# A non-local layer and a graph layer on one core: a shared PSUM bank, a second row bank, operand copies on ScalarE, and a scale chain in steps

### What is the reference?

```python
# layer 0, x: 8 images, 64 channels, 4096 positions
f = einsum('bcn,bcm->bnm', theta_x, phi_x)
y = einsum('bnm,bcm->bcn', softmax(f), g_x)
f1 = einsum('bcn,ck->bnk', phi_x, mb)
y1 = einsum('bnk,ck->bcn', softmax(f1 * 32 ** -0.5), mb)
x = conv1x1(y, W_w, W_b) + x + conv1x1(y1, Wz1_w, Wz1_b)
# layer 1 (the graph layer)
f = einsum('bic,bcj->bij', x^T, x)
out = einsum('bij,bjc->bic', softmax(f), x^T @ weight)^T + x
```

### Which lines change?

turn_ps also takes the projection to the output and the values of layer 0, so proj_ps goes. Its bank becomes a third row bank: layer 0 keeps one (two where it runs alone), layer 1 always has two. Turns that used turn_ps now wait for the projection's reader. The copies of the layer 1 operands (64x512, q1a and q1b) move from VectorE, 16-bit to 16-bit, to ScalarE, float32 with a scale to 16-bit. The first four layer 1 rows of the next image move into the end of graph_last, and the rest of the fill's rows, operands and values are spread over the steps of graph_fill anew. The chain that computes an image's scales on VectorE is cut into five parts and the bias, each placed behind a different step; its arithmetic is the same.

```diff
@@ -81,6 +81,13 @@
     ROW_AT = {}
     for row in range(32):
         ROW_AT.setdefault(13 * row // 16, []).append(row)
+    ROW1_AT = {}
+    for row in range(PER, 32):
+        ROW1_AT.setdefault(13 * (row - PER) // 14, []).append(row)
+    TILE1 = [13 * (PER * tile - PER) // 14 for tile in range(8)]
+    X1_HI_AT = {max(TILE1[tile] - 6, 0): tile for tile in range(2, 8)}
+    X1_LO_AT = {TILE1[tile] - 3: tile for tile in range(2, 8)}
+    VALUES1_AT = {TILE1[tile] + 2 if tile else 0: tile for tile in range(8)}
     GRAPH_FIRST = {29: 0, 30: 1, 32: 2, 33: 3}
 
     def group_no(b, g):
@@ -190,13 +197,12 @@
 
         SC1, INV1, FACTOR1, LOGIT1, LIFT1 = (slice(0, 2), slice(2, 4), slice(4, 5), slice(5, 6), slice(6, 7))
 
-        row_ps = psum("row_ps", [P, 2, GROUP], F32)
+        row_ps = psum("row_ps", [P, 3, GROUP], F32)
         col_ps = psum("col_ps", [P, 2, GROUP], F32)
         acc_ps = [psum(f"acc_ps_{n}", [P, GROUP], F32) for n in range(2)]
         turn_ps = psum("turn_ps", [P, GROUP], F32)
-        proj_ps = psum("proj_ps", [P, GROUP], F32)
-
-        theta_ps, phi_ps, v0_ps = col_ps[:, 0, :], acc_ps[0], proj_ps
+
+        theta_ps, phi_ps, v0_ps = col_ps[:, 0, :], acc_ps[0], turn_ps
         v1_ps = acc_ps[1]
 
         weights_loaded = sem("weights_loaded")
@@ -272,7 +278,9 @@
 
         def row_bank_of(layer, i, two):
 
-            return row_ps[:, (layer + i) % 2 if two else layer, :]
+            if layer == 1:
+                return row_ps[:, 1 + i % 2, :]
+            return row_ps[:, i % 2 if two else 0, :]
 
         def col_bank_of(layer, c, two):
 
@@ -339,7 +347,7 @@
                 if layer == 1 and kt == 0 and i == 0:
                     pe.wait_ge(q1b_cleared, group_no(b, g) + 1)
                     pe.sem_inc(y_seen, 1)
-                pe.wait_ge(row_free[layer], tile0(b, layer, g) + kt * PER + i + (1 if two else 2))
+                pe.wait_ge(row_free[layer], tile0(b, layer, g) + kt * PER + i + (1 if two or layer == 1 else 2))
                 ps = row_bank_of(layer, i, two)
                 queries = bass.ds(g * GROUP + i * P, P)
                 keys = bass.ds(kt * GROUP, GROUP)
@@ -492,7 +500,7 @@
 
                 pe.wait_ge(yt_free[0], group_no(b, g) + 2)
                 pe.wait_ge(x1_ready, group_no(b, g) + 1)
-                pe.matmul(proj_ps[:, :], w_out[:, :], y_t[:, :], start=True, stop=True)\
+                pe.matmul(turn_ps[:, :], w_out[:, :], y_t[:, :], start=True, stop=True)\
                     .then_inc(proj_psum_ready, 1)
 
             def turn_peak(b, turn_seen, seen):
...
@@ -673,14 +681,14 @@
                         if (kt, c) == (3, 1):
                             project_out(e, s)
                         if (kt, c) == (5, 3) and last:
-                            turn_peak(e + 1, yt_free[0], n0 + 2)
+                            turn_peak(e + 1, x1_ready, n0 + 2)
                 for layer, k in PAIR_END:
                     if layer == 0:
                         end_step(0, e, s + 1, k, False, lambda: turn_maxima_0(e, s + 2, max_rows_ready[1], n1 + 2))
                     elif last:
                         end_step(1, b, s, k, False, lambda: turn_maxima_1(b, s + 1, peak_all_ready, e + 2))
                     else:
-                        end_step(1, b, s, k, False, lambda: turn_maxima_1(b, s + 1, yt_free[0], n0 + 2))
+                        end_step(1, b, s, k, False, lambda: turn_maxima_1(b, s + 1, x1_ready, n0 + 2))
 
             def graph_last(b, e, f):
 
@@ -698,30 +706,33 @@
                             turn_rows(0, e, g, peak_all_ready, f + 1)
                     if u == 4:
                         project_out(e, g)
-                    if u == 7 and b is not None:
-                        turn_rows(1, b, g - 1, yt_free[0], group_no(e, g) + 2)
+                    if u == 6 and b is not None:
+                        turn_rows(1, b, g - 1, x1_ready, group_no(e, g) + 2)
+                    if u == 9 and b is not None:
+                        pe.wait_ge(yt_free[1], group_no(b, g) + 1)
                     if f is not None:
                         fill0(f, u)
                 if f is not None:
                     for k in range(PER + BC):
                         if k == PER and b is not None:
                             pe.wait_ge(exp_ready[1], tile0(e, 1, 0))
-                        if b is not None:
-                            first_end(0, f, k, k < BC,
-                                      lambda: turn_maxima_0(f, 0, yt_free[1], group_no(b, g) + 1))
-                        else:
-                            first_end(0, f, k, k < BC,
-                                      lambda: turn_maxima_0(f, 0, yt_free[0], group_no(e, g) + 2))
+                        first_end(0, f, k, k < BC,
+                                  lambda: turn_maxima_0(f, 0, v32_ready[0], group_no(f + 1, 0)))
+                        if k >= BC:
+                            rows1(e, k - BC, False)
 
             def graph_fill(b, e, f):
 
                 two_rows = f is None
 
                 def beside(u):
-                    for row in ROW_AT.get(u - 2, ()):
+                    if u == 0 and f is None:
+                        for row in range(PER):
+                            rows1(e, row, True)
+                    for row in ROW1_AT.get(u, ()):
                         rows1(e, row, two_rows)
-                    if u - 4 in TILE_AT:
-                        project_values(1, e, TILE_AT[u - 4])
+                    if u in VALUES1_AT:
+                        project_values(1, e, VALUES1_AT[u])
                     if u == 7 and b is not None:
                         if f is not None:
                             turn_rows(1, b, NG - 1, bank_max_ready, group_no(f, 0) + 1)
@@ -863,6 +874,9 @@
                 act.wait_ge(x1_lo_ready, max(n, 1))
                 act.activation(k1a[:, cols], x1[:, cols], ACT.Copy, scale=by)
                 act.activation(x1_full[:, j % 2, :], x1[:, cols], ACT.Copy, scale=by).then_inc(x1_hi_ready, 1)
+                act.activation(q1a[0:C, cols], x1[0:C, cols], ACT.Copy, scale=by[0:C])
+                act.activation(q1b[0:C, cols], x1[0:C, cols], ACT.Copy, scale=by[0:C])\
+                    .then_inc(x1_copies_ready, 1)
 
             def residual(b, g):
 
@@ -952,10 +966,10 @@
                             exp_tile(f, 0, 0, u + 2)
                         else:
                             end_step(0, f, 0, u - NC + PER)
-                    if u + 5 in TILE_AT and TILE_AT[u + 5] > 1:
-                        x1_hi(e, TILE_AT[u + 5])
-                    if u - 6 in TILE_AT:
-                        values32(e, TILE_AT[u - 6])
+                    if u in X1_HI_AT:
+                        x1_hi(e, X1_HI_AT[u])
+                    if u - 2 in VALUES1_AT:
+                        values32(e, VALUES1_AT[u - 2])
                     if u in GRAPH_FIRST:
                         first_end(1, e, GRAPH_FIRST[u])
                 if f is not None:
...
-            def image_scales(b):
...
+            def image_scales(b, part):
+
+                (image_bounds, image_powers, image_units, image_factors, image_lifts)[part](b)
...
@@ -1333,7 +1372,7 @@
                 cols = bass.ds(g * GROUP, GROUP)
                 image = x_keep[:, :] if g == NG - 1 else x_sb[:, cols]
                 v.wait_ge(proj_psum_ready, group_no(b, g) + 1)
-                v.scalar_tensor_tensor(x1[:, cols], proj_ps[:, :], b_out[:, :], image,
+                v.scalar_tensor_tensor(x1[:, cols], turn_ps[:, :], b_out[:, :], image,
                                        ALU.add, ALU.add).then_inc(x1_ready, 1)
 
             def image_lo(e, j):
@@ -1341,13 +1380,6 @@
                 v.wait_ge(x_hi_ready, group_no(e, j) + 1)
                 v.scalar_tensor_tensor(x16[C:P, cols], x_sb[C:P, cols], scales0(e)[0][C:P, 3:4], x16[C:P, cols],
                                        ALU.mult, ALU.subtract).then_inc(x16_ready, 1)
-
-            def x1_copies(b, j):
-
-                cols = bass.ds(j * GROUP, GROUP)
-                v.wait_ge(x1_hi_ready, group_no(b, j) + 1)
-                v.tensor_copy(q1a[0:C, cols], k1a[0:C, cols])
-                v.tensor_copy(q1b[0:C, cols], k1a[0:C, cols]).then_inc(x1_copies_ready, 1)
 
             def keep_image(e):
                 v.tensor_copy(x_keep[:, :], x_sb[:, (NG - 1) * GROUP:]).then_inc(image_kept, 1)
@@ -1397,8 +1429,9 @@
                                 peak_of_image(b + 1)
                 for _, k in SOLO_END[0]:
                     end_step(0, b, g, k, True, "solo")
-                    if k == 3 and g == NG - 1:
-                        image_scales(b + 1)
+                    if k < 5 and g == NG - 1:
+                        image_scales(b + 1, k)
+                    if k == 5 and g == NG - 1:
                         scale_bias(b + 1)
 
             def solo_slot_1(b, g):
@@ -1442,9 +1475,14 @@
                             if (kt, c) == (6, 1):
                                 peak_of_image(e + 1)
```

(56 more changed lines are left out.)

### What did one profiled run look like?

How to read it: one execution, slowest core, us unless ns; L and a number is a source line. 1 busy time by engine, 2 the same in 40 slices (tenths; PEclk the granted TensorE clock), 3 DMA queues, 4 the chain that set the end, 5 groups by cost and what they waited for, 6 DMA issues and landing times.

```text
span 5644.9 us, 131416 instructions
## 1 busy us (share of the span) xinstructions
PE 5045.6 (89%) x54408; PEld 3008.3 (53%) x54408; DVE 4612.8 (82%) x7816; ACT 3421.9 (61%) x5185; POOL 3438.3 (61%) x3054
## 2 busy tenths in 40 slices
PE   5877999879998799978999789997899979999899
PEld 2333656536655466644556446564566635566466
DVE  7877999679986799868988689886899868987676
ACT  4565666646666566665666556665566655666455
POOL 4665666656666566666666566665666665666434
PEclk8987999989999899998999899997999989999899
DMA  0000000000000000000000000000000000000000
GB/s 20 11 7 1 8 7 7 5 2 8 7 7 5 4 6 7 7 5 4 9 7 5 5 4 9 7 7 3 3 9 7 7 3 2 3 4 3 3 5 5
DMA packets 17187, 34.25 MB, mean 6 GB/s; under 512 B 3600, under 2 KB 4304, under 8 KB 16592
## 3 DMA queue, kind: packets, MB, share of 16 engines
q1 hardware_dynamic: 16592, 25.85, 1.6%
HBM read 17.45 MB, written 8.39 MB: 5 GB/s over the span
## 4 chain that ended last, share of the span: by engine, by line
PE 64%; DVE 29%; issue 2%; ACT 2%; POOL 2%; SPq 0%; DMA 0%; DVEq 0%; POOLq 0%; ACTq 0%
PE acc_ps L401 16%; DVE max_part L1212 12%; PE row_ps L350 7%; PE row_ps L347 7%; PE row_ps L351 7%; PE col_ps L374 6%; PE col_ps L375 6%; DVE w_rest L1244 6%; PE col_ps L371 5%; PE acc_ps L406 2%; PE acc_ps L405 2%; POOL w_rest L983 2%; DVE max_cols L1234 2%; DVE v L1207 1%; DVE neg_max L1217 1%
## 5 line engine op out<-in xcount | busy, mean ns | idle before, releaser
L983 POOL TENSOR_TENSOR w_rest<-w_exp 128x512 f16<-128x512 f32 x2672 | 3033.3, 1148 | 1995.3 <-ACT w_exp L775 1969.3
L775 ACT ACTIVATE w_exp<-col_ps,scales 128x512 f32<-128x512 f32 x4096 | 2813.6, 687 | 1939.2 <-PE col_ps L375 1201.9
L1212 DVE TENSOR_REDUCE max_part<-row_ps 128x1 f32<-128x512 f32 x4096 | 2743.8, 684 | 818.7 <-PE row_ps L351 454.5
L401 PE MATMUL acc_ps<-v,w_exp 128*128 128x65 f16 (+1 forms) x14336 | 1741.3, 209 | 172.5 <-DVE w_rest L1244 118.7
L401 PE MATMUL acc_ps<-v,w_rest 128*128 128x65 f16 (+1 forms) x14336 | 1727.1, 208 | 0.0
L401 PEld LDWEIGHTS acc_ps<-v,w_exp 128*128 128x128 bf16 x14336 | 1256.6, 100 | 821.6 <-DVE w_rest L1244 241.6
L401 PEld LDWEIGHTS acc_ps<-v,w_rest 128*128 128x128 f16 x14336 | 1212.3, 100 | 446.5 <-issue 43.4
L1244 DVE TENSOR_TENSOR w_rest<-w_exp 128x512 f16<-128x512 f32 x1424 | 1170.1, 825 | 87.7 <-ACT w_exp L775 87.2
L347 PE MATMUL row_ps<-k,q 96*128 96x512 f16 x2048 | 834.8, 411 | 131.4 <-DVE max_part L1212 113.4
L350 PE MATMUL row_ps<-k1a,q1a 128*128 128x512 f16 x2048 | 810.6, 396 | 90.9 <-DVE max_part L1212 82.8
L371 PE MATMUL col_ps<-q,k 98*128 98x512 f16 x2048 | 819.8, 400 | 2.5 <-ACT w_exp L775 2.5
(11 more groups left out here) (157 smaller groups left out, 4714.4 us busy)
## 6 DMA issues: line engine op xcount, KB each, us to landing
x_sb<-x_dram SPq DMA_DIRECT2D x128, 128.0 KB, 2.8
out_dram<-out_sb SPq DMA_DIRECT2D x64, 128.0 KB, 2.4
w_stat<-wstat_dram SPq DMA_DIRECT2D x1, 192.0 KB, 2.5
w_proj<-weights_dram SPq DMA_DIRECT2D x1, 144.0 KB, 2.8
bank<-bank_dram SPq DMA_DIRECT2D x1, 128.0 KB, 2.2
g_bias<-g_bias_dram SPq DMA_DIRECT2D x1, 64.0 KB, 2.0
ident<-ident_dram SPq DMA_DIRECT2D x1, 64.0 KB, 2.1
w_out<-out_w_dram SPq DMA_DIRECT2D x1, 32.0 KB, 2.2
```

Of the source, the lines that this page charges most:

```text
L401: mm = pe.matmul(at, part, values, start=opens, stop=last, skip_group_check=True)
L775: act.activation(w_exp[layer][:, t % PER, :], col_bank_of(layer, t, two_cols(b, layer, g)), ACT.Exp, scale=by).then_inc(exp_ready[layer], 1)
L983: pool.tensor_tensor(w_rest[layer][:, c, :], w_exp[layer][:, c, :], upper(exp_upper[layer], c, 0, GROUP), ALU.subtract)\
L1212: v.tensor_reduce(max_part[layer][:, i, kt:kt + 1], row_bank_of(layer, i, two), AX_X, ALU.max)\
```

### How fast was the old version?

| what | value |
|---|---|
| median of 3 runs | 5641.13 us |
| profiled execution, its time / its span | 5646.7 / 5644.9 us |
| busy: TensorE matmul, VectorE, ScalarE, GpSimd | 89%, 82%, 61%, 61% |
| chain that ended last: TensorE, VectorE | 64%, 29% |
| mean granted TensorE clock | 0.938 of full speed |
| scale chain of one image on VectorE, first start to last end | 1053.20 to 1058.66 us |

### What happened to the run time?

New time over old: 0.9731, so faster.

The changed kernel takes 5486.94 us (median of 4 runs, 5475.25 to 5494.96) where the kernel before took 5639.22 us beside it (4 runs): a ratio of 0.9731, 95% interval 0.971 to 0.9751, so 152 us less. The forecast was 5565 us.

What follows compares the result with a forecast made beforehand. It took TensorE to bound the pair slots, and matmul and reduction running one after the other the transitions. Bounds of 83 + 64 + 36 = 183 us, some 40% taken (about 76 us), gave 5565 us, range 5490 to 5630 us.

Steps and rivals of the forecast that it cites:

- In the pair slots little is left to win: Pair slots: TensorE bounds the kernel, 19.82 of 20 us busy at full clock; 20 us forecast over the 49 slots.
- The bound of the second bank: Layer 1's rows: with another bank TensorE need not wait for the reduction before, 82.8 us of waits at most.
- whose 113.4 us were to stay: Layer 0's rows: their 113.4 us of TensorE waits for reductions stay, since that layer keeps one bank.
- The discount to 40%: Whole kernel: some 40% of the summed bounds, about 76 us, since they overlap and waits partly become others in pair slots.
- bounds of 183: Whole kernel: upper bounds for second bank, copies and scale chain, 83 + 64 + 36 = 183 us.
- the forecast's ceiling for it: Seven images: the 5.4 us scale chain no longer holds back splits and rows behind it, at most 36 us.
- the wait that the forecast meant: Transitions: copies leave VectorE for ScalarE, 32.4 + 31.5 = 63.9 us of VectorE time.
- The added waits: Fill: TensorE waits for VectorE to read the shared bank, mid-fill and at its end; ScalarE's operand passes delay exponentials.
- the slower ending: Transitions: new waits stop TensorE about 6 us more per transition than is won, giving 5685 us; chance of slower 0.15.

### Why was the prediction wrong?

The direction was right, the size was half. 76 us were forecast and 152 us measured, so that the time of 5486.94 us fell 3 us under the range. The forecast counted waits of TensorE alone: 8 us in each of the seven transitions between images, and 20 us in the 49 pair slots, in which layer 1 of one image runs beside layer 0 of the next. Between the two profiled executions 157 us went. In the table, clock is half of the time in which TensorE was busy at 1.2 GHz instead of 2.4, from the trace's clock records; waits are the rest, its idle time and what its busy time lost at full clock:

| stage | forecast, us | measured | of it waits | of it clock |
|---|---|---|---|---|
| 49 pair slots | -20 | -74.0 | -42 | -32 |
| 7 transitions | -56 | -64.4 | -23 | -41 |
| start, first image, first fill | 0 | -18.7 | +3 | -21 |
| whole span | -76 | -157 | -63 | -94 |

**The main cause of the measured outcome** is that TensorE ran at its full clock for longer: the time in which it was busy at half clock fell from 582 to 393 us, which is 94 of the 157 us. The other 63 us are waits saved, most of them by the second row bank: with that bank taken out of the changed kernel again, the pair slots took 37.9 us more at the same clock (half-clock time in them 34 us in both). The clock's part in the pair slots stood out without the bank: the changed kernel with one row bank took 36 us less in them than the kernel before, which has one too, at 34 us of half-clock time for 103. What the other parts gave is clock: with the copies, the scale chain or the order of the fill put back alone, the profiled execution took 30, 41 and 47 us more, and with the clock's cost taken off 4 to 9 us less. That the clock costs time is shown by two slots with the same instructions at the same times up to its fall: one fell to 1.2 GHz and took 78.14 us, the other stayed at 2.4 GHz and took 74.96. In the fills, the second half of each transition, TensorE's idle time fell from 161 to 132 us and its busy time at half clock from 253 to 167 us (with half of that taken off, its busy time is 371 us in both); there waits and low clock come together, and no run took one without the other, so that split is arithmetic, not shown.

**"In the pair slots little is left to win" was the step that failed.** 20 us were forecast for the 49 slots; 74.0 us came. It was read from TensorE's busy time, 19.82 of 20 us in one window at full clock. Busy time of pipelined matmuls with modelled ends hides short waits: an undisturbed slot still became 1.0 us shorter at full clock, 74.96 to 74.00 us, with TensorE's idle time the same (2.4 and 2.5 us). And one window at full clock hid the slots in which the clock fell.

**The clock had no term at all.** The forecast named a clock of 0.64 to 0.74 in the transitions and then priced only waits. So it was luck that the transitions came out near their forecast: waits gave 23 us where 56 were forecast, and the clock another 41.

**The bound of the second bank, 82.8 us at most,** counted the waits of the matmul rows alone. The weight loads ahead of these matmuls waited 188.6 us for the same reductions, with nearly all of the 82.8 inside, and 48.1 us after the change. In an undisturbed slot the load's wait fell from 1.9 to 0.8 us, about the 1.0 us that the slot gained. A bound on waits was also no bound on time: the bank alone, put into the kernel before, gave 84 us; of the 75 us in its profiled execution 23 are clock and 52 waits. And layer 0's row matmuls, whose 113.4 us were to stay, waited 81.5 us after the change, though 126.2 with the bank alone.

**The discount to 40%** was near for the waits (76 us forecast, 63 measured, of bounds of 183), but not for where they lay. That a wait taken away becomes another was right: the weighing waits 167.3 us for VectorE's splits, 118.7 before. Undoing one part at a time in the changed kernel cost 49 us (bank), 29 us (copies), 25 us (chain) and 43 us (order of the fill), 146 us together. The parts do not act alone either: the chain spread by itself gave 10 us, and the forecast's ceiling for it was 36 (seven times 5.4 us would be 38).

**The order of the fill had no term either.** The four rows moved into the end stage of a transition (graph_last) and the respread operands and values are worth 43 us when undone. The forecast told of the move in the change and then priced only bank, copies and chain.

**The copies** were 63.9 us of VectorE time, of which 29 us came back with the copies put back on VectorE, not as the wait that the forecast meant: with the clock's cost taken off, the two kernels differ by 4 us.

**The added waits** were foreseen and small. The seven end stages grew by 7.9 us in all, 1.1 us each; one of their new waits, of layer 0's rows for VectorE to read the shared bank, stands in the trace (line, count | busy us, mean ns | idle before it, by what ended it):

```profile
L355 PE MATMUL row_ps<-k,q 96*128 96x512 f16 x2048 | 819.1, 403 | 105.3 <-DVE max_part L1251 81.5 <-DVE neg_max L1256 16.8 <-DVE out_sb L1367 5.9
```

5.9 us over the whole run, where the slower ending needed 6 us net in every transition. ScalarE's longer operand passes cost little that shows: layer 1's column matmuls waited 26.8 us for its exponentials, 23.4 before.

What stays open: why the clock fell at one slot's end and not at another's with the same instructions, and by what the parts of the change keep it up. Undoing copies, chain or order raised the half-clock time in the pair slots from 34 to 67, 116 and 109 us; undoing the bank left it at 34.

### What carries over to other kernels?

Split a span before reading its waits: TensorE's idle time, its busy time at half clock (half of it is the clock's cost), and the rest. Span times granted clock is the quick form, but it charges the clock for idle time too: here 119 us in place of 94. Where a producer and a consumer hand one PSUM bank to and fro, read the row of the weight load as well as the matmul's: here the load's 188.6 us held nearly all of the matmul's 82.8, and adding them would count these twice. Behind a stall of TensorE of 1.0 us the clock fell once and cost 3.2 us, so parts that look too small to matter alone may be worth taking together.

### What did the runs show of the hardware?

The 68.7 us of a pair slot ahead of a fall of the clock can be the same, instruction by instruction and to 6 ns, as 68.7 us with no fall: 1.0 us of idle TensorE ended both, and the slot that fell paid 3.2 us.

TensorE's waits can stand on the weight load's row while the matmul's shows less: 188.6 us against 82.8 for the same reductions.

The small copies on VectorE varied fourfold. Four that stood almost in a row before the change (start, us):

```profile
1156.57 0.44 DVE L1349 COPY q1a<-k1a 64x512 f16<-64x512 f16 x1
1156.93 0.28 DVE L1350 COPY q1b<-k1a 64x512 f16<-64x512 f16 x1
1157.13 0.28 DVE L1349 COPY q1a<-k1a 64x512 f16<-64x512 f16 x1
1157.34 1.12 DVE L1350 COPY q1b<-k1a 64x512 f16<-64x512 f16 x1
```

The last one ran beside a GpSimd split that lay from 1157.15 to 1158.31 us, and ended just behind it. The Trainium skill's page "SBUF — State Buffer", section "Terms", tells of a port pair that VectorE and GpSimd hold in turn for a whole instruction; this copy agrees with that, though no run here took GpSimd away from it.
